# A DLRM tower on one core: idle products ahead of the first turns, two tiles laid out in parts, turned x copied by two engines

**Profile.** How to read it: one execution, slowest core, us unless ns; L and a number is a source line. 1 busy time by engine, 2 the same in 40 slices (tenths; PEclk the granted TensorE clock), 3 DMA queues, 4 the chain that set the end, 5 groups by cost and what they waited for, 6 DMA issues and landing times.

```text
span 825.0 us, 13696 instructions
## 1 busy us (share of the span) xinstructions
PE 800.2 (97%) x4954; PEld 704.6 (85%) x4954; DVE 542.7 (66%) x985; ACT 524.4 (64%) x1032; POOL 541.8 (66%) x570
## 2 busy tenths in 40 slices
PE   5898998999999999999999999999999999999998
PEld 3577797898989889898988989898998989898897
DVE  6866756767666667667666666766667676666840
ACT  7775655667576566757666575756656675765821
POOL 6777777777777777777767777777777777500000
PEclk9987899999999999999999999999999999999999
DMA  5733112121212112111211212121121212120000
GB/s 133 193 87 91 23 24 71 23 67 22 61 24 70 25 24 71 23 57 23 71 23 25 71 23 61 21 68 24 35 59 24 67 22 61 23 64 18 17 1 1
DMA packets 67005, 38.95 MB, mean 47 GB/s; under 512 B 50768, under 2 KB 63041, under 8 KB 66938
## 3 DMA queue, kind: packets, MB, share of 16 engines
q1 hardware_dynamic: 48730, 33.08, 14.6%
q0 software_dynamic: 18048, 4.66, 6.3%
q10 hardware_dynamic: 160, 0.35, 0.1%
HBM read 22.04 MB, written 15.99 MB: 46 GB/s over the span
## 4 chain that ended last, share of the span: by engine, by line
PE 93%; DVE 4%; ACT 2%; DMA 1%; issue 1%; SPq 0%; DVEq 0%; ACTq 0%
PE mps L535 17%; PE zps L488 12%; PE x1ps L500 10%; PE x1ps L501 10%; PE x1ps L502 10%; PE gps L524 5%; PE gps L522 4%; PE gps L523 4%; PE x1ps L507 3%; PE mps L558 3%; PE zps L478 3%; PE mps L547 2%; PE x1ps L497 2%; PE mps L548 2%; DVE zl L907 1%; PE mps L566 1%
## 5 line engine op out<-in xcount | busy, mean ns | idle before, releaser
L413 POOL DMA_INDIRECT emb<-tbl_dram,ids_all x564 | 541.1, 959 | 174.8 <-issue 173.3
L654 ACT ACTIVATE zh<-zps 128x512 fp32r<-128x512 f32 x384 | 229.3, 597 | 169.2 <-PE zps L488 166.8
L907 DVE TENSOR_TENSOR zl<-zps,zh 128x512 fp32r<-128x512 f32 x384 | 262.8, 685 | 50.6 <-ACT zps L655 49.5
L927 DVE COPY gt<-gps 128x320 f32<-128x320 f32 x256 | 125.1, 489 | 162.6 <-PE gps L524 159.9
L655 ACT ACTIVATE zps<-zps 128x512 f32<-128x512 f32 x384 | 229.1, 597 | 0.0
L488 PE MATMUL zps<-x2t,sel 80*128 80x512 f32 x384 | 171.1, 447 | 4.0 <-DVE x2t L902 4.0
L535 PE MATMUL mps<-gt,w_sb 128*128 128x128 f32 x1248 | 161.4, 275 | 0.0
L535 PEld LDWEIGHTS mps<-gt,w_sb 128*128 128x128 f32 x1248 | 156.6, 191 | 4.0 <-issue 0.2
L500 PE MATMUL x1ps<-zh,w0h 128*128 128x512 f32 x384 | 153.5, 400 | 0.0
L501 PE MATMUL x1ps<-zh,w0l 128*128 128x512 f32 x384 | 153.0, 398 | 0.0
L502 PE MATMUL x1ps<-zl,w0h 128*128 128x512 f32 x384 | 151.4, 394 | 0.0
(11 more groups left out here) (119 smaller groups left out, 730.0 us busy)
## 6 DMA issues: line engine op xcount, KB each, us to landing
xrows<-x SPq DMA_DIRECT2D x16, 960.0 KB
xdiag<-xrows SPq DMA_DIRECT2D x256, 40.0 KB
emb<-tbl_dram,ids_all POOLq DMA_INDIRECT x564
wt<-w_top_dram SPq DMA_DIRECT2D x2, 512.0 KB
gt<-tens_dram SPq DMA_DIRECT2D x1, 781.2 KB
gt<-w_first_dram SPq DMA_DIRECT2D x1, 384.0 KB, 12.3
dense<-part_rows SPq DMA_DIRECT2D x6, 64.0 KB
gt<-w_second_dram SPq DMA_DIRECT2D x1, 320.0 KB
```

What stands on the lines that cost most here:

```text
L413: pool.indirect_dma_start(emb[u][:, f, :], None, tables[f], bass.IndirectOffsetOnAxis(ap=ids_all[:, t, f:f + 1], axis=0)).then_inc(emb_fir ...
L654: act.activation(zh[:, s % ZRING, :], src, ACT.Square).then_inc(zh_made, 1)
L907: dve.tensor_tensor(zl[:, s % ZRING, :], src, zh[:, s % ZRING, :], ALU.subtract).then_inc(zl_made, 1)
L927: dve.tensor_copy(gt[t % 2][:, :, g * GB:(g + 1) * GB], gps[a % 2][:, 0:GB * MX].rearrange("n (b m) -> n m b", b=GB)).then_inc(g_copied, 1)
```

**Starting point.**

- time, median of 3: 825.42 us (825.24 to 827.85)
- profiled execution: its time, its span: 827.25 us, 825.0 us
- TensorE products busy: 800.2 us (97%), 4954
- VectorE busy: 542.7 us (66%)
- ScalarE busy: 524.4 us (64%)
- GpSimd busy: 541.8 us (66%)
- chain that ended last: PE 93%, DVE 4%, ACT 2%, DMA 1%, issue 1%
- granted TensorE clock, mean: 0.988

**Task.**

```python
# ids (2048, 39); 39 tables of rows of 16; dense_ctx (2048, 16)
e = jnp.stack([tbl_0[ids[:, 0]], ..., tbl_38[ids[:, 38]]], axis=1)      # (2048, 39, 16)
X0 = Xi = e
for W in (L0_rec_W0, L0_rec_W1):                                        # (39*39, 128), (39*128, 128)
    z = jnp.einsum('bmd,bnd->bdmn', X0, Xi).reshape(B, D, 39 * mi)      # mi: fields of Xi
    Xi = jnp.einsum('bdp,po->bod', z, W)
    res.append(Xi)
z = jnp.sum(jnp.concatenate(res, axis=1), axis=-1)                      # (2048, 256)
h = jnp.concatenate([z, dense_ctx], axis=1)
h = jnp.maximum(h @ W_top1 + b_top1, 0.0)
h = jnp.maximum(h @ W_top2 + b_top2, 0.0)
y = h @ W_top3
```

**Change tried.** Four idle products (results unused) run after w0h is made, four after rz is made and four after its rounded copies are, all ahead of the first turns; the idle products before the first slot become six. Tiles 1 and 2 are laid out in three parts in three successive slots (from slot 19 and 20 of the tile before), in place of one piece in slot 20; their turns stand before fills 23, 24, 24 and 24 in place of 21 to 24, and fill 24 is the first of the tile itself. ScalarE copies the odd bursts of these tiles' turned x, VectorE the even ones. Rows looked up for the ten-lane tables go directly into emb. sel is rounded by ScalarE, and two loads in the head change queue or place.

```diff
@@ -94,7 +94,12 @@
 
 DENSE_AT = 9
 
-IDLE_TURN, IDLE_SUMS = 4, 3
+
+IDLE_X, IDLE_TURN, IDLE_SUMS = 4, 4, 6
+
+LATE_TILES = {1: 19, 2: 20}
+
+SHARED = 3
 
 
...
@@ -217,11 +221,11 @@
 
         def lay_out_fill(t):
 
-            return 20 if t <= 2 else 17
+            return LATE_TILES.get(t, 17)
 
         def turn_fills(t):
 
-            return {17: (19, 20, 22, 23), 20: (21, 22, 23, 24)}[lay_out_fill(t)]
+            return (23, 24, 24, 24) if t in LATE_TILES else (19, 20, 22, 23)
 
         def turns_before(s):
 
...
@@ -249,12 +253,10 @@
 
         def wait_turned_copied(pe, t, k):
 
-            if t > 0:
-                pe.wait_ge(x2t_copied, TX * t + k + 1 - TX // 2)
-            elif k % 2:
-                pe.wait_ge(x2t_first, k // 2 + 1)
+            if t >= SHARED:
+                pe.wait_ge(x2t_copied, TX // 2 * SHARED + TX * (t - SHARED) + k + 1)
             else:
-                pe.wait_ge(x2t_copied, k // 2 + 1)
+                pe.wait_ge(x2t_shared if k % 2 else x2t_copied, TX // 2 * t + k // 2 + 1)
 
         def wait_bank_free(pe, n):
 
...
@@ -333,7 +335,6 @@
         @block.sync
         def _(sp):
             sp.dma_start(ids_all[:, 0, :], ids[0:P, :]).then_inc(ids_in[0], 16)
-            sp.dma_start(lanes_sb[:], lanes).then_inc(lanes_in, 16)
             sp.dma_start(eye, pick).then_inc(eye_in, 16)
             sp.dma_start(lane_of, lane_ids).then_inc(lane_ids_in, 16)
             sp.dma_start(tens_sb.rearrange("h f r -> h (f r)"), tens).then_inc(tens_in, 16)
...
@@ -482,7 +483,7 @@
                 n = entry_of_fill(s)
                 t, q, c = s // STEP, s // FILLS % QUARTERS, s % FILLS
                 if s % STEP == 0:
-                    for k in (TX - 2, TX - 1) if t == 0 else (TX - 1,):
+                    for k in (TX - 2, TX - 1) if t < SHARED else (TX - 1,):
                         wait_turned_copied(pe, t, k)
                 wait_bank_free(pe, n)
                 pe.matmul(zps[n % ZBANKS][:], sel[:, c * P:(c + 1) * P],
...
@@ -571,21 +572,26 @@
                 for _ in range(n):
                     pe.matmul(mps[:], w0h[:, 0, :], w0h[:, 0:4, :].rearrange("k c n -> k (c n)"), start=True, stop=True)
 
+            pe.wait_ge(w0_high, 1)
+            keep_busy(IDLE_X)
+            for semaphore in (rz_made, rzh_made):
+                pe.wait_ge(semaphore, 1)
+                keep_busy(IDLE_X)
             pe.wait_ge(ident_rounded, 1)
             pe.wait_ge(ident_made, 2)
             pe.wait_ge(sel_made, 1)
             for k in range(TX):
                 turn_x(0, k)
-            pe.wait_ge(w0_high, 1)
             keep_busy(IDLE_TURN)
             for s in range(AHEAD):
                 sum_pairs(s)
             pe.wait_ge(w0_low, 1)
             keep_busy(IDLE_SUMS)
             for s in range(SLOTS):
+                turns = turns_before(s + AHEAD) if s + AHEAD < ALL else []
+                for t, k in turns:
+                    turn_x(t, k)
                 if s + AHEAD < ALL:
-                    for t, k in turns_before(s + AHEAD):
-                        turn_x(t, k)
                     sum_pairs(s + AHEAD)
                 if 1 <= s <= ALL:
                     layer1(s - 1)
...
@@ -616,7 +622,6 @@
             def lay_out_first():
 
                 act.wait_ge(looked_made, HEAD_ROUNDS)
-                act.copy(emb[0][:, TEN_AT:EIGHT_AT, :], looked_tens[:, 0, :, :])
                 act.copy(emb[0][:, EIGHT_AT:FIELDS, :], looked_eights[:, 0, :, :]).then_inc(looked_put, 1)
                 act.wait_ge(ones_made, 3)
                 act.wait_ge(looked_put, 1)
...
@@ -630,13 +635,31 @@
                 act.wait_ge(emb_in[0], 16 * gathers(0))
                 act.copy(x2[:, :, FIRST_PART:TEN_AT], x[:, :, FIRST_PART:TEN_AT]).then_inc(xh_made, 1)
 
+            def lay_out_part(t, n):
+
+                u = t % 2
+                x = emb[u][:].rearrange("b m d -> b d m")
+                if n == 0:
+                    wait(act, xl_made, t - 1)
+                    act.wait_ge(looked_made, HEAD_ROUNDS)
+                    act.copy(emb[u][:, EIGHT_AT:FIELDS, :], looked_eights[:, t, :, :]).then_inc(looked_put, 1)
+                    act.wait_ge(looked_put, t + 1)
+                    act.wait_ge(emb_in[u], 16 * gathers(t))
+                    wait(act, rows_out[1 - u], 16 * ((t + 1) // 2))
+                    act.wait_ge(x_turned, TX * t)
+                    act.copy(x2[:, :, 0:FIRST_PART], x[:, :, 0:FIRST_PART]).then_inc(xh_first, 1)
+                elif n == 1:
+                    act.copy(x2[:, :, FIRST_PART:FIELDS], x[:, :, FIRST_PART:FIELDS]).then_inc(xh_made, 1)
+                else:
+                    act.wait_ge(rz_made, t + 1)
+                    act.copy(x2[:, :, ZAGAIN:ZAGAIN + REST], rz[:])
+                    act.copy(x2[:, :, ZHIGH:ZHIGH + REST], rz[:]).then_inc(rzh_made, 1)
+
             def lay_out(t):
                 u = t % 2
                 if t < EIGHT_TILES:
                     wait(act, xl_made, t - 1)
                     act.wait_ge(looked_made, ROUNDS if t >= LT else HEAD_ROUNDS)
-                    if t < TEN_TILES:
-                        act.copy(emb[u][:, TEN_AT:EIGHT_AT, :], looked_tens[:, t, :, :])
                     act.copy(emb[u][:, EIGHT_AT:FIELDS, :], looked_eights[:, t, :, :]).then_inc(looked_put, 1)
                     act.wait_ge(looked_put, t + 1)
                 act.wait_ge(emb_in[u], 16 * gathers(t))
...
@@ -670,9 +693,13 @@
                 act.wait_ge(halved, halvings(r + 1))
                 if FIRST_ROUNDS <= r < HEAD_ROUNDS:
                     j = pairs_of(r)
-                    out = looked_tens[:].rearrange("b t f d -> b (t f) d")[:, j[0]:j[-1] + 1, :]
-                    act.copy(out, lookup_bank(r)[:, 0:len(j) * TEN * D].rearrange("b (a l d) -> b a l d", l=TEN, d=D)[:, :, 0, :]
-                             ).then_inc(looked_made, 1)
+                    src = lookup_bank(r)[:, 0:len(j) * TEN * D].rearrange("b (a l d) -> b a l d", l=TEN, d=D)[:, :, 0, :]
+                    for t in range(TEN_TILES):
+                        a = [n for n in range(len(j)) if j[n] // len(TENS) == t]
+                        if a:
+                            f = TEN_AT + j[a[0]] % len(TENS)
+                            last = act.copy(emb[t][:, f:f + len(a), :], src[:, a[0]:a[-1] + 1, :])
+                    last.then_inc(looked_made, 1)
                 else:
                     f, first = (r, 0) if r < FIRST_ROUNDS else (r - HEAD_ROUNDS, LT)
                     act.copy(looked_eights[:, first:first + LT, f, :],
...
@@ -683,9 +710,11 @@
                          zeros.unsqueeze(1).to_broadcast([P, GB, XK])).then_inc(diag_cleared, 1)
 
             act.dma_start(high_ids, ids_looked).then_inc(high_in, 16)
+            act.dma_start(lanes_sb[:], lanes).then_inc(lanes_in, 16)
+            act.wait_ge(zeros_made, 1)
+            clear(0)
             act.dma_start(eights_sb.rearrange("h f r -> h (f r)"), eights).then_inc(eights_in, 16)
-            act.wait_ge(zeros_made, 1)
-            for g in range(CLEARED_FIRST):
+            for g in range(1, CLEARED_FIRST):
                 clear(g)
             act.wait_ge(lanes_in, 16)
             made = 0
...
@@ -697,10 +726,13 @@
                     keep(r - KEPT)
                 if r < CLEARED_BETWEEN:
                     clear(CLEARED_FIRST + r)
+                if r == HEAD_ROUNDS - 2:
+                    act.wait_ge(sel_in, 16)
+                    act.copy(sel[:], self_).then_inc(sel_made, 1)
             lay_out_first()
             for k in range(1, TX, 2):
                 act.wait_ge(x_turned, k + 1)
-                act.copy(*x2t_and_turned(0, k)).then_inc(x2t_first, 1)
+                act.copy(*x2t_and_turned(0, k)).then_inc(x2t_shared, 1)
             for s in range(SLOTS):
                 for r in range(ROUNDS - LATE, ROUNDS):
                     if s == 2 + len(EIGHT_BITS) * (r + 1 + LATE - ROUNDS):
...
@@ -729,9 +761,19 @@
                     act.wait_ge(x1_turned, i + 1)
                     wait(act, g_summed, GQ * i)
                     act.copy(x1[:, 0, :, :].rearrange("p g n -> p (g n)"), x1ps[i % 2][:]).then_inc(x1_high, 1)
-                if s // STEP + 1 < TILES and s % STEP == lay_out_fill(s // STEP + 1):
-                    lay_out(s // STEP + 1)
+                t = s // STEP + 1
+                n = s % STEP - lay_out_fill(t)
+                if t in LATE_TILES and 0 <= n < 3:
+                    lay_out_part(t, n)
+                elif t < TILES and n == 0:
+                    lay_out(t)
                 if s < ALL:
+                    for t, k in turns_before(s):
+                        if t < SHARED and k % 2:
+                            act.wait_ge(x_turned, TX * t + k + 1)
+                            if t >= 2:
+                                act.wait_ge(x1_summed, STEP * (t - 1))
+                            act.copy(*x2t_and_turned(t, k)).then_inc(x2t_shared, 1)
                     square(s)
 
```

(33 more changed lines are left out.)

**Predicted.** TensorE was taken to bound the kernel nearly everywhere, busy 97% of the span. The terms summed as 825.4 - 2.5 (head) - 4 (tile 1) - 0.5 (tile 2) = 818.4 us, range 813 to 824.

**Effect.** The kernel now needs 1.2% less time.

The changed kernel takes 815.07 us (median of 4, 813.79 to 817.27) against 825.33 us before (822.46 to 827.85): a ratio of 0.988, 95% interval 0.984 to 0.9919. The profiled execution has a span of 813.5 us against 825.0, and TensorE's products are busy for 793.1 us of it (97%), against 800.2.

The account below looks back on a forecast made before the run.

Parts of the forecast that it names:

- less idleness: Tile 1: with the layout cut between squares and copies on both engines, TensorE was expected to idle less than 4.95 us.
- a stall of 2 to 3 us: Tile 1: expected to remain, as three turns stand directly before the next tile's first sum, behind the last two fills' banks.
- Tile 1 was put at 4 us: From 70 to 90 us: about 4 us won from 4.95 us of TensorE idleness and 5 lost to low clock.
- The half-and-half reading of idleness and low clock: Tile 1: 4.95 us idle plus 5 from a clock of 0.65 to 0.67; half counted as won, about 4 us.
- Tile 2 was put at 0.5 us: Tile 2: TensorE idles 2.2 us at full clock, of which 0.5 us was to be won.
- The head was put at 2.5 us: Head: idle products give 2.4 GHz for turns and first sums; fewer ScalarE copies and sel's moved rounding bring 0.2 to 0.3.
- The way to the other side: Turns in a row delay products, the clock falls at both tiles, head idle products delay turns: 828 us; slower 0.06.

**Why the prediction was right, and where its terms were off.**

The main cause of the measured gain is that the turns of tiles 1 and 2 were moved back against their layout. With that line alone changed in the kernel before, it took 817.89 us instead of 825.87 (ratio 0.9909, 0.9885 to 0.9932), 8.0 of the whole change's 10.3 us. With everything of the tiles undone and the head left changed, it took 823.85 us (0.9987, 0.9967 to 1.0006).

The forecast of the time came true in part for another reason than it gave. It counted on the layout in parts and on the copies by two engines for less idleness, and took the later turns for a cost, a stall of 2 to 3 us that would remain. The runs show the reverse: the later turns are the gain, and the parts and the shared copies add little. That the sum fits its range is also luck, since the tiles brought more than forecast (8.8 us against 4.5) and the head, by the medians, less (1.9 against 2.5).

How it works: TensorE runs its products in program order, two fills ahead of the other engines. Before, the first turn of tile 1 stood in its slot 19, while the layout was in slot 20 of ScalarE and VectorE, so it stood ahead of work that was ready and waited 2.58 us. Then the sums behind the turns waited for copies of turned x, three times. With the turns before fills 23, 24, 24 and 24 the first stands in slot 21, behind a layout in slot 20 (in the changed kernel the last of the three parts is still in slot 21, and 1.38 us of wait is left). The three bursts after it stand together: the last two wait 0.56 us for the bank that VectorE's copy of the first burst frees, and the fill behind them 0.72 us for theirs, or 1.16 where VectorE copies alone.

From fill 20 to fill 28 the traces can be split into idle time (the waits of a quarter of a microsecond or more that TensorE's timeline names, with the 0.22 us at the late first turn) and the rest. The rest is the same products each time, so what it exceeds the shortest by is put down to the clock, as the windows bear out (0.65 and 0.67 in the kernel before, 1.00 in the shortest):

| kernel | fills 20 to 28 | waits | rest |
|---|---|---|---|
| before | 24.25 | 2.58 + 0.47 + 0.47 + 1.43 = 4.95 | 19.30 |
| changed | 19.23 | 1.38 + 0.56 + 0.72 = 2.66 | 16.57 |
| late turns alone | 16.09 | 0.22 + 0.31 + 0.56 + 1.16 = 2.25 | 13.84 |
| changed, no idle products ahead of the turns | 15.55 | 0.48 + 0.56 + 0.72 = 1.76 | 13.79 |
| changed, VectorE copies all bursts | 17.70 | 0.63 + 0.56 + 1.16 = 2.35 | 15.35 |
| changed, layout in one piece | 16.29 | 1.06 + 0.56 + 0.72 = 2.34 | 13.95 |
| before, two loads moved | 22.05 | 2.59 + 0.81 + 0.81 + 1.42 = 5.63 | 16.42 |
| changed, tiles 1 and 2 as before | 24.45 | 2.57 + 0.47 + 0.69 + 1.42 = 5.15 | 19.30 |

So of the 5.0 us won at tile 1 between the first two rows, 2.3 are shorter waits and 2.7 are clock, and 2.7 more are lost to the clock even in the changed kernel's trace. (The kernel before with idle products at tile 1 has more products there and is left out.) Over all rows the stretch takes 23.6 us on average in the three with the early turns and 17.0 in the five with the late ones. The waits of the two kinds never overlap (4.95 to 5.63 against 1.76 to 2.66), and the rest of the stretch hardly overlaps (16.42 to 19.30 against 13.79 to 16.57). At tile 2 the three kernels with the early turns take 17.67 or 17.68 us for fills 44 to 50, those with the late ones 14.86 to 15.45, and 17.44 in the one trace where the clock fell there. That makes 6.6 us at tile 1 and 2.0 at tile 2 in the mean of these traces, near the 8.8 us that the tiles are worth in the times. That the shorter waits are what holds the clock up is likely but not shown: executions of the changed kernel went both ways, two with a mean clock of 0.996 and two with 1.00.

Point by point:

- The change was forecast to win 7.0 us, to 818.4; it won 10.3, to 815.07, in the range of 813 to 824. The direction and the places (head, tile 1, tile 2) were right.
- Tile 1 was put at 4 us, called half of a loss of 4.95 us of idleness and 5 of low clock; half of that would be 5.0. The trace shows 5.0, and the mean of all traces 6.6. The half-and-half reading of idleness and low clock was the right one; the stall that was to remain, 2 to 3 us, measures 2.66, and 1.76 without the idle products ahead of the first turns.
- Tile 2 was put at 0.5 us; this term was mis-sized. It measures 2.24 us (fills 44 to 50 take 17.68 us before, 15.44 changed), because its three waits of 1.41, 0.81 and 0.79 us become two of 0.38 and 0.72. The idleness of 2.2 us was read from one window, 120 to 130 us, and the third wait stands behind it, at 136.53. The clock reads 1.00 there on both sides, so here shorter waits win nearly all by themselves.
- The head was put at 2.5 us, from the clock held up by the idle products. The mechanism is there in the traces: 16 turns in 1.96 us instead of 2.91, from the first turn to fill 4 6.35 us instead of 8.47, and without the idle products fill 4 comes 2.4 us later. In the time it can't be confirmed: without the idle products the kernel took 815.67 us against 815.07. In the trace without them the clock held at tile 1, where in the other it fell. That the two are tied isn't shown, and with the layout in one piece the idle products stood in the head and the clock held in both places (812.16 us).
- The other 2.1 us of lead in the head's trace are not the change's. The two moved loads alone left the time at 825.7 us (ratio 1.0007, 0.9986 to 1.0028). And two kernels whose code is that of before up to there, the one with only the turns moved and the one with idle products at tile 1, reached their last lookup at 35.83 and 35.92 us, as early as the changed one (36.07), where the trace of before has 38.58. The last part shows what differs.
- The layout in parts and the copies on both engines, which the prediction counted on for less idleness, bring little. With the layout in one piece the kernel took 814.1 us, and with VectorE copying alone 816.16, both within the spread of the changed kernel (813.79 to 817.27). Each was taken out by itself; the kernel with the late turns alone has neither, nor the changed head, and the 2.8 us by which it is slower than the changed one are not told apart from nothing (ratios 0.9885 to 0.9932 and 0.984 to 0.9919 overlap).
- The way to the other side, three turns in a row that hold up the products behind them longer than before, did not come: that hold-up is 0.56 + 0.72 us at tile 1 against 0.47 + 0.47 + 1.43 before.

The order of the head's direct copies and of sel's rounding was not tried apart; what is known is that the head as a whole is worth 0.1%, give or take 0.2%, that is between 0.5 us lost and 2.7 us won.

**What to carry to other kernels.**

An engine that runs ahead in program order should meet a product no earlier than the slot in which its operand is made: count both engines' slots before splitting work or sharing copies, since moving one line of order brought 8.0 of 10.3 us here. A stretch won in the head of one trace need not show in the time (2.4 us there, 0.6 in the medians here), so idle products are judged by the time of the whole kernel over several executions. And the same stretch should be read in several traces before a microsecond of it is put down to a change.

**What the runs showed of the hardware.**

The speed of TensorE's first products differs between executions. The same twelve lookup products with their spread, in the kernel before and in the one with late turns alone, whose heads are the same code up to the first turns:

```profile
15.17 1.46 PE L445 MATMUL x1ps<-gt 125*128 125x128 bf16 x12
16.56 0.60 PE L422 MATMUL zps<-h,gt 15*128 15x512 bf16 x1
```

```profile
14.05 0.84 PE L445 MATMUL x1ps<-gt 125*128 125x128 bf16 x12
14.83 0.39 PE L422 MATMUL zps<-h,gt 15*128 15x512 bf16 x1
```

The granted clock of 10 to 20 us reads 1.00 for both, though the spread takes 0.60 us in the first and 0.39 in the second. 0.60 us is also what it takes in the trace with VectorE copying all bursts where the granted clock is low (0.69 in 20 to 30 us), so these are likely the durations of the lower level, which the row of the granted clock doesn't show here. The kernel before keeps them until 25.28 us, the other until 13.73. Their last lookups stand 2.75 us apart (38.58 and 35.83), of which 0.67 was there at the first spread (8.00 and 7.33). This is probably part of the spread of 822 to 828 us of the kernel before. The Trainium skill, "TensorE: Matmul & The Clock Gate", Part 1, says that the point at which the products speed up varies from run to run, by half a microsecond either way, with where the kernel's start falls in the monitor's count. The traces agree that it varies, but here by 11.5 us (25.28 and 13.73), far more than the page gives; what makes it vary here no run shows.

Waits of like length met the clock differently: it fell after 2.58 us in the kernel before (0.65 in 70 to 80 us), and after a wait of 2.59 us with the two loads alone it was still 1.00 in that window and fell only in the next (0.66).
